# A fused attention and mixture-of-experts kernel: row destinations kept in a ring of their own, row buffers refilled after the scaling, and an end stage without GpSimd

## Chip, cores and metric

The kernel runs on one core of one Trainium2 chip. The metric is device time in microseconds (us) of one execution; lower is better. A core has five engines that run their own instruction streams: TensorE (PE), VectorE (DVE), ScalarE (ACT), GpSimd (POOL) and SyncE (SP). They meet only at semaphores.

## The reference

The input x holds 2 x 1024 tokens of width 128. Two blocks follow each other, each with a layer norm before and after it and its input added at the end:

```python
x = x + _layernorm(attn(_layernorm(x)))          # 16 heads of width 8, 4 key/value groups, softmax
x = x + _layernorm(ffn(_layernorm(x)))

# ffn, per token row of xf (2048 x 128):
shared = silu(xf @ sg) * (xf @ su) @ sd
top_idx, gates = ...                              # 4 of 32 experts, from the 4 best of 8 groups
capacity = int(2048 / 32 * 4 * 1.25)              # 320 rows per expert
buf[e, p] = xf[token]                             # the tokens that chose expert e, in order
h = silu(buf @ wg[e]) * (buf @ wu[e])             # 128 -> 256
out_e = h @ wd[e]                                 # 256 -> 128
routed[token] += out_e[e, p] * gate
return shared + routed
```

## The kernel before, in words

**Stages.** Attention runs over four quarters of 512 tokens (TensorE and ScalarE, about 30 to 310 us of the span). Beside it, one quarter behind, VectorE routes the tokens and GpSimd scatters each token's normed row, its gate and its destination into `slots_dram` with indirect DMAs (L473). A short stage computes the shared expert. Then comes the expert stage, then the end stage.

**Expert stage.** The 32 experts are worked in 16 pairs (`EPAIRS`). A pair has 640 rows (`SLOTS`) in five tiles of 128 (`SC` = 5). A row has 130 words (`ROW`): 128 of data, the gate in word `D`, and in word `D + 1` the row of `routed_dram` to which the result goes. Per pair k:

- SyncE loads weights (`load_up`, L384 and L385; `load_down`, L388) and the rows (`load_rows`, L395 and L396, four DMAs) into rings of four buffers, `wgu_s`, `wd_s` and `xin`.
- TensorE turns the rows (`turn_rows`, L888), multiplies by the up weights (`up`, L901, 16 products per pair in two halves `ab`) and by the down weights (`down`, L920, 24 products into banks 6 and 7).
- ScalarE copies the turned rows (L625) and applies silu (L633).
- VectorE multiplies gate and up halves (`gated`, L1300) and scales the results by the gates out of `xin` into `yo`, a ring of two (`results`, L1308 and L1310). The end of L1310 raises `y_ready`.
- GpSimd sends the five result tiles to `routed_dram`, five indirect DMAs (L482), whose destinations it reads out of `xin`. Their landing raises `y_sent[k % 4]`.

The order on each engine is written out by hand. TensorE's is: `up(k, 0)`, `turn_rows(k + 1)`, `down(k - 1)`, `up(k, 1)`. VectorE's is: `gated(k, 0)`, `results(k - 1)`, `gated(k, 1)`. SyncE works through one queue in order; for pair k from 4 on:

```python
                sp.wait_ge(ex_psum, 4 * (k - WR + 1))
                load_up(k, k % WR)
                sp.wait_ge(y_psum, k - WR + 1)
                load_down(k, k % WR)
                sp.wait_ge(y_sent[k % XR], 16 * SC * (k // XR))
                load_rows(k, k % XR)
```

So buffer k % 4 of `xin` is loaded again when the sends of pair k - 4 have landed. `results(k)` also waits on `y_sent` of pair k - 2, since `yo` has two buffers.

**End stage.** When all sends have landed, SyncE loads the 8192 routed rows back in four chunks of 1 MB (L416, `back[c]`, four rows per token). Per chunk, VectorE adds rows 0 and 1 of each token (`add_first_pair`, L1322), GpSimd adds rows 2 and 3 (`add_second_pair`, L489), and TensorE sums the shared result and both sums in a bank of PSUM by products with the identity (L939, then L942 and L944). VectorE takes mean and variance (L961, L964), adds epsilon (L1331); ScalarE takes the root (L650); VectorE inverts it (L1333) and makes the shift (L1334); ScalarE normalizes (L653); GpSimd adds the input (L498); SyncE stores the chunk (L419).

Of the kernel before, what the change touches and what calls it, by code (L numbers as in the profile page):

```python
# [7 lines left out]
I32 = mybir.dt.int32  # L8
# [39 lines left out]
ROW = D + 2  # L48
# [12 lines left out]
def build(nc, x, Wq, Wk, Wv, Wo, gcent, ecent, ebias, wg, wu, wd, sg, su, sd, out):  # L61
    with ExitStack() as ctx:
# [124 lines left out]
        hg = xnT[:, :, 0:CAP]  # L187
        hT = later(ER, 2, HC, CAP)
        yo = later(ER, SC, D)
        fin = attT[:].rearrange("p c (t d) -> p c t d", d=D)  # L190

        back = [home.rearrange("p (t j d) -> p t j d", j=TOPK, d=D)
# [92 lines left out]
        y_sent = [sem(f"y_sent{r}") for r in range(XR)]  # L285
        back_loaded = [sem(f"back_loaded{c}") for c in range(CHUNKS)]
        first_pair = sem("first_pair")
        second_pair = sem("second_pair")
        sum_psum = sem("sum_psum")
        var2_ready = sem("var2_ready")  # L290
        std2_ready = sem("std2_ready")
        rstd2_ready = sem("rstd2_ready")
        normed2_ready = sem("normed2_ready")
# [15 lines left out]
        def _(sp):  # L309
# [95 lines left out]
            for k in range(WR, EPAIRS):  # L405
                sp.wait_ge(ex_psum, 4 * (k - WR + 1))
                load_up(k, k % WR)
                sp.wait_ge(y_psum, k - WR + 1)
                load_down(k, k % WR)
                sp.wait_ge(y_sent[k % XR], 16 * SC * (k // XR))  # L410
                load_rows(k, k % XR)

            for r in range(XR):
# [10 lines left out]
        def _(pool):  # L424
# [54 lines left out]
            for k in range(EPAIRS):  # L479
                pool.wait_ge(y_ready, k + 1)  # L480
                for c in range(SC):
                    gp.indirect_dma_start(out=routed_dram[:, :],  # L482
                                          out_offset=bass.IndirectOffsetOnAxis(ap=xin[:, k % XR, c, D + 1:ROW].bitcast(U32), axis=0),
                                          in_=yo[:, k % ER, c, :], in_offset=None,
                                          bounds_check=TOK * TOPK - 1, oob_is_err=False).then_inc(y_sent[k % XR], 16)
            def add_second_pair(c):

                pool.wait_ge(back_loaded[c], 16)
                gp.tensor_tensor(back[c][:, :, 2, :], back[c][:, :, 2, :], back[c][:, :, 3, :], ALU.add).then_inc(second_pair, 1)  # L489

            add_second_pair(0)
            add_second_pair(1)
            for c in range(CHUNKS):
                if c + 2 < CHUNKS:
                    add_second_pair(c + 2)

                pool.wait_ge(normed2_ready, c + 1)
                gp.tensor_tensor(fin[:, c], fin[:, c], xs[:, c * CT:(c + 1) * CT, :], ALU.add).then_inc(fin_ready, 1)  # L498


        @block.scalar
        def _(act):
# [143 lines left out]
            pair(EPAIRS - 1, 1, more=False)  # L646

            for c in range(CHUNKS):
                act.wait_ge(var2_ready, c + 1)
                sc.activation(std[:], var[:], ACT.Sqrt).then_inc(std2_ready, 1)  # L650
                act.wait_ge(rstd2_ready, c + 1)
                for t in range(CT):
                    last = sc.activation(fin[:, c, t, :], banks[:, c, t * D:(t + 1) * D], ACT.Identity,  # L653
                                         scale=rstd2[:, c, t:t + 1], bias=minus2[:, c, t:t + 1])
                last.then_inc(normed2_ready, 1)
# [3 lines left out]
        def _(pe):  # L659
# [280 lines left out]
            for c in range(CHUNKS):  # L940
                pe.wait_ge(first_pair, c + 1)
                te.matmul(banks[:, c, :], ident[:], back[c][:, :, 0, :], start=False, stop=False)  # L942
                pe.wait_ge(second_pair, c + 1)
                te.matmul(banks[:, c, :], ident[:], back[c][:, :, 2, :], start=False, stop=True).then_inc(sum_psum, 1)  # L944


        @block.vector
        def _(dve):
# [354 lines left out]
            def results(k, r, first=False):  # L1303

                dve.wait_ge(y_psum, k + 1)
                if not first:
                    dve.wait_ge(y_sent[(r + 2) % XR], 16 * SC * ((k - 2 - (r + 2) % XR) // XR + 1))
                ve.tensor_tensor(yo[:, r % ER, 0:CT, :], banks[:, 6, :].rearrange("p (c d) -> p c d", d=D),  # L1308
                                 xin[:, r, 0:CT, D:D + 1].broadcast_to([P, CT, D]), ALU.mult)
                ve.tensor_scalar(yo[:, r % ER, CT, :], banks[:, 7, 0:D], xin[:, r, CT, D:D + 1], None, ALU.mult).then_inc(y_ready, 1)  # L1310
# [9 lines left out]
            def add_first_pair(c):  # L1320
                dve.wait_ge(back_loaded[c], 16)
                ve.tensor_tensor(back[c][:, :, 0, :], back[c][:, :, 0, :], back[c][:, :, 1, :], ALU.add).then_inc(first_pair, 1)  # L1322

            add_first_pair(0)
            for c in range(CHUNKS):
                if c + 1 < CHUNKS:
                    add_first_pair(c + 1)
                dve.wait_ge(sum_psum, c + 1)
                total = banks[:, c, :].rearrange("p (t d) -> p t d", d=D)
                moments(lambda t: total[:, t, :])  # L1330
                ve.tensor_scalar(var[:], mv[:, :, 1], EPS, None, ALU.add).then_inc(var2_ready, 1)  # L1331
                dve.wait_ge(std2_ready, c + 1)
                link(ve.reciprocal(rstd2[:, c, :], std[:]))  # L1333
                ve.scalar_tensor_tensor(out=minus2[:, c, :], in0=mv[:, :, 0], scalar=-1.0, in1=rstd2[:, c, :],  # L1334
                                        op0=ALU.mult, op1=ALU.mult).then_inc(rstd2_ready, 1)


# [20 lines left out]
```

## Time and profile before

| what | us |
|---|---|
| median of 3 runs | 544.8 |
| lowest and highest of the 3 | 543.32, 547.52 |
| the profiled execution, its own time | 548.18 |
| span of the profiled execution, first to last instruction | 546.4 |
| busy in the span: PE, DVE, ACT, POOL | 465.4, 202.0, 326.1, 168.8 |

The profile is one execution. Its rows give a start in us from the start of the span, a duration, the engine and the line; times without a unit are us. In a timeline row, what stands in square brackets is how long the engine was idle before the row, and what ended that. The profiled execution took 548.18, which is 3.4 more than the median of the three runs and 0.7 more than the highest of them; 1.8 of it lie around the span.

### The profile page before, as it was taken

Reading aid. Unit: us, or ns where it says so; the run is one execution under the profiler, and the core shown is the slowest. Engines: PE = TensorE matmul, PEld = TensorE weight load, DVE = VectorE, ACT = ScalarE, POOL = GpSimd, SP = SyncE. Lnnn points to the kernel's source line nnn. Section 1 sums busy time; section 2 is a strip of 40 time slices with the busy share of each in tenths; the row PEclk is TensorE's granted clock in tenths of the full one; section 3 lists DMA queues with packets and bytes.
Section 4 is the critical chain, followed back from the end, with each engine's and each line's share of the span. In section 5 each row is a group of like instructions: output and inputs, shape, how many; then the busy total and the mean of one; then the engine's idle time right before and its main releaser. Section 6 shows DMA issues by size and latency. Waiting matters only on the chain.

```text
span 546.4 us, 7961 instructions
## 1 busy us (share of the span) xinstructions
PE 465.4 (85%) x2661; PEld 204.0 (37%) x2661; DVE 202.0 (37%) x729; ACT 326.1 (60%) x413; POOL 168.8 (31%) x196
## 2 busy tenths in 40 slices
PE   3859999999999999999999857929999898999160
PEld 1412222242322323223232234517767575776020
DVE  4730200027650276502765177203343332333072
ACT  2747999989899898998989733203332222222022
POOL 4000000000207202072020742720654656557352
PEclk9957999999999999999999987868999999999786
DMA  3367699400001000010000260032344546430351
GB/s 103 96 143 182 137 291 376 147 1 2 0 2 55 24 0 0 0 54 22 0 0 1 66 216 1 15 81 78 114 124 139 166 143 187 139 115 22 125 211 58
DMA packets 50230, 49.68 MB, mean 91 GB/s; under 512 B 6263, under 2 KB 42367, under 8 KB 50202
## 3 DMA queue, kind: packets, MB, share of 16 engines
q1 hardware_dynamic: 45594, 43.22, 27.5%
q0 software_dynamic: 4608, 6.11, 3.5%
q8 instruction: 15, 0.25, 0.2%
q14 instruction: 13, 0.11, 0.1%
HBM read 29.64 MB, written 22.82 MB: 96 GB/s over the span
## 4 chain that ended last, share of the span: by engine, by line
PE 63%; DMA 9%; issue 8%; DVE 8%; POOL 5%; ACT 3%; SPq 2%; POOLq 0%; ACTq 0%; DVEq 0%
PE banks L743 23%; PE banks L728 23%; PE banks L901 5%; PE banks L920 5%; POOL routed_dram L482 3%; DMA region<-slots_dram 3%; DMA routed_dram<-region 3%; POOL slots_dram L473 2%; ACT probs L577 2%; PE banks L888 2%; PE banks L778 1%; SPq L395 1%; DMA probs<-routed_dram 1%; DMA kst<-ksplit 1%; PE banks L804 1%
## 5 line engine op out<-in xcount | busy, mean ns | idle before, releaser
L577 ACT ACTIVATE probs<-banks 128x1024 f32<-128x1024 f32 x256 | 248.4, 1021 | 32.1 <-PE banks L728 29.7
L728 PE MATMUL banks<-region,kst 75*128 (+1 forms) x512 | 140.8, 391 | 7.3 <-DMA kst<-ksplit 5.4
L743 PE MATMUL banks<-probs,vst 128*32 128x512 f32 x1024 | 139.0, 615 | 1.5 <-ACT probs L577 1.3
L482 POOL DMA_INDIRECT routed_dram<-region x80 | 77.7, 971 | 74.5 <-DVE region L1310 54.7
L728 PEld LDWEIGHTS banks<-region,kst 75*128 (+1 forms) x512 | 40.3, 99 | 145.8 <-issue 121.8
L473 POOL DMA_INDIRECT slots_dram<-rows,slot_u x64 | 62.5, 976 | 78.5 <-DVE slot_u L1249 60.3
L901 PE MATMUL banks<-region 128*128 128x320 f32 x256 | 77.6, 447 | 1.8 <-ACT region L625 0.9
L633 ACT ACTIVATE xnT<-banks 128x320 f32<-128x320 f32 x64 | 28.0, 437 | 83.3 <-PE banks L901 82.3
L1114 DVE COPY attT<-banks 128x512 f32<-128x512 f32 x16 | 11.1, 692 | 138.6 <-PE banks L743 138.6
L462 POOL COPY xfT<-xfTq 128x512 f32<-128x512 f32 x4 | 2.4, 610 | 193.7 <-DVE xfTq L1182 186.8
L901 PEld LDWEIGHTS banks<-region 128*128 128x128 f32 x256 | 47.0, 195 | 25.6 <-issue 10.6
L1300 DVE TENSOR_TENSOR region<-xnT,banks 128x320 f32<-128x320 f32 x64 | 31.3, 488 | 61.4 <-ACT xnT L633 61.4
L920 PE MATMUL banks<-region 128*128 128x128 f32 (+1 forms) x384 | 43.8, 283 | 1.1 <-issue 1.1
L743 PEld LDWEIGHTS banks<-probs,vst 128*32 128x32 f32 x1024 | 20.3, 108 | 53.9 <-ACT probs L577 36.1
L920 PEld LDWEIGHTS banks<-region 128*128 128x128 f32 (+1 forms) x384 | 37.8, 173 | 6.4 <-issue 4.3
L1308 DVE TENSOR_TENSOR region<-banks,region 128x512 f32<-128x512 f32 x16 | 11.1, 692 | 44.3 <-PE banks L920 44.3
L888 PE MATMUL banks<-ident,region 128*128 128x128 f32 x80 | 13.0, 298 | 16.9 <-DMA region<-slots_dram 16.9
L625 ACT COPY region<-banks 128x640 f32<-128x640 f32 x16 | 11.1, 692 | 21.5 <-PE banks L888 21.0
L852 PE MATMUL banks<-xfT,sgu 128*128 128x512 f32 x32 | 19.2, 754 | 3.0 <-DVE attT L1284 3.0
L888 PEld LDWEIGHTS banks<-ident,region 128*128 128x128 f32 x80 | 9.8, 152 | 23.0 <-DMA region<-slots_dram 12.5
L650 ACT ACTIVATE std<-var 128x4 f32<-128x4 f32 x4 | 0.8, 205 | 26.7 <-DVE var L1331 26.7
L942 PE MATMUL banks<-probs,ident 128*128 128x512 f32 x4 | 3.2, 893 | 14.2 <-DVE probs L1322 14.2
(179 smaller groups left out, 345.5 us busy)
## 6 DMA issues: line engine op xcount, KB each, us to landing
slots_dram<-blank SPq DMA_DIRECT2D x16, 325.0 KB, 8.7
region<-slots_dram SPq DMA_DIRECT2D x32, 130.0 KB, 2.3
routed_dram<-zeros SPq DMA_DIRECT2D x16, 256.0 KB, 8.1
region<-L_ffn_wg_dram SPq DMA_DIRECT2D x16, 256.0 KB
region<-L_ffn_wu_dram SPq DMA_DIRECT2D x16, 256.0 KB
region<-L_ffn_wd_dram SPq DMA_DIRECT2D x16, 256.0 KB, 4.0
region<-qsplit SPq DMA_DIRECT2D x9, 384.0 KB
probs<-routed_dram SPq DMA_DIRECT2D x2, 1024.0 KB, 7.7
```

Of the source, the lines that this page charges most:

```text
L473: gp.indirect_dma_start(out=slots_dram[:, :], out_offset=bass.IndirectOffsetOnAxis(ap=slot_u[:, q, k:k + 1], axis=0), in_=rows[:, t, j, :] ...
L482: gp.indirect_dma_start(out=routed_dram[:, :], out_offset=bass.IndirectOffsetOnAxis(ap=xin[:, k % XR, c, D + 1:ROW].bitcast(U32), axis=0), ...
L577: sc.activation(probs[:, p % PBUFS, :], banks[:, s:s + 2, :].rearrange("p a n -> p (a n)"), ACT.Exp, scale=SCALE).then_inc(exp_done, 1)
L625: sc.copy(xinT[:, r % ER, :], banks[:, 0:2, :].rearrange("p a n -> p (a n)")[:, 0:SLOTS]).then_inc(xinT_ready, 1)
L633: sc.activation(hg[:, h, :], banks[:, 2 + 2 * h, 0:CAP], ACT.Silu).then_inc(ex_silu, 1)
L728: last = te.matmul(banks[:, 2 * ring_of(p) + j, :], kst[:, ds((q // 2) * (2 * GROUPS * CH) + (kt // CT * GROUPS + g) * CH + kt % CT * P, P ...
L743: mm = te.matmul(banks[32 * hh:32 * hh + VW, PV_BANK, :], vst[:, g % 2, kt, :], probs[:, (p - 1 + hh // 2) % PBUFS, hh % 2 * CH:(hh % 2 + ...
L852: last = te.matmul(banks[:, 2 * h + k, :], sgu[:, k, h * P:(h + 1) * P], xfT[:, c * CH:(c + 1) * CH], start=True, stop=True)
L888: last = te.transpose(banks[:, c // CT, c % CT * P:(c % CT + 1) * P], xin[:, r, c, 0:D], ident[:])
L901: last = te.matmul(banks[:, 2 + 2 * h + m, 0:CAP], wgu_s[:, r % WR, m, ab, h * P:(h + 1) * P], tok, start=True, stop=True)
L920: last = te.matmul(banks[at:at + n, 6 + c // CT, c % CT * P:(c % CT + 1) * P], hT[:, r % ER, ab, h, s0:s0 + n], wd_s[:, r % WR, ab, h, :], ...
L1300: ve.tensor_tensor(hT[:, r % ER, ab, h], hg[:, h, :], banks[:, 3 + 2 * h, 0:CAP], ALU.mult).then_inc(ex_h, 1)
```

## The change

Four edits, in the expert stage and the end stage.

1. A new ring `yrow` of four buffers holds the destinations. In `results`, VectorE first copies word `D + 1` of the pair's 640 rows (128 x 5 words) from `xin` to `yrow`, and GpSimd's sends read their destinations there.
2. SyncE's wait before `load_rows` is now on `y_ready` of pair k - 4 (the scaling is done), not on `y_sent` (the sends have landed).
3. GpSimd has no work after its last send. TensorE adds rows 2 and 3 of each token with a product each, so three products per chunk in place of two. VectorE adds the input, chunk by chunk, each one turn later (`add_input`).
4. ScalarE's root takes the variance out of `mv` and epsilon as its bias, so VectorE's add of epsilon is gone.

```diff
+        yrow = later(XR, SC)
...
                 load_down(k, k % WR)
-                sp.wait_ge(y_sent[k % XR], 16 * SC * (k // XR))
+                sp.wait_ge(y_ready, k - XR + 1)
                 load_rows(k, k % XR)
...
                     gp.indirect_dma_start(out=routed_dram[:, :],
-                                          out_offset=bass.IndirectOffsetOnAxis(ap=xin[:, k % XR, c, D + 1:ROW].bitcast(U32), axis=0),
+                                          out_offset=bass.IndirectOffsetOnAxis(ap=yrow[:, k % XR, c:c + 1].bitcast(U32), axis=0),
...
-            def add_second_pair(c):
-
-                pool.wait_ge(back_loaded[c], 16)
-                gp.tensor_tensor(back[c][:, :, 2, :], back[c][:, :, 2, :], back[c][:, :, 3, :], ALU.add).then_inc(second_pair, 1)
...
-                pool.wait_ge(normed2_ready, c + 1)
-                gp.tensor_tensor(fin[:, c], fin[:, c], xs[:, c * CT:(c + 1) * CT, :], ALU.add).then_inc(fin_ready, 1)
...
-                act.wait_ge(var2_ready, c + 1)
-                sc.activation(std[:], var[:], ACT.Sqrt).then_inc(std2_ready, 1)
+                act.wait_ge(mv2_ready, c + 1)
+                sc.activation(std[:], mv[:, :, 1], ACT.Sqrt, bias=eps_s[:, 0:1]).then_inc(std2_ready, 1)
...
                 te.matmul(banks[:, c, :], ident[:], back[c][:, :, 0, :], start=False, stop=False)
-                pe.wait_ge(second_pair, c + 1)
-                te.matmul(banks[:, c, :], ident[:], back[c][:, :, 2, :], start=False, stop=True).then_inc(sum_psum, 1)
+                te.matmul(banks[:, c, :], ident[:], back[c][:, :, 2, :], start=False, stop=False)
+                te.matmul(banks[:, c, :], ident[:], back[c][:, :, 3, :], start=False, stop=True).then_inc(sum_psum, 1)
...
                     dve.wait_ge(y_sent[(r + 2) % XR], 16 * SC * ((k - 2 - (r + 2) % XR) // XR + 1))
+                ve.tensor_copy(yrow[:, r, :].bitcast(I32), xin[:, r, :, D + 1].bitcast(I32))
...
+            def add_input(c):
+
+                dve.wait_ge(normed2_ready, c + 1)
+                ve.tensor_tensor(fin[:, c], fin[:, c], xs[:, c * CT:(c + 1) * CT, :], ALU.add).then_inc(fin_ready, 1)
+
...
-                moments(lambda t: total[:, t, :])
-                ve.tensor_scalar(var[:], mv[:, :, 1], EPS, None, ALU.add).then_inc(var2_ready, 1)
+                for t in range(CT):
+                    last = ve.bn_stats(stats[:, t, :], total[:, t, :])
+                link(last)
+                if c:
+                    dve.wait_ge(rstd2_ready, c)
+                for t in range(CT):
+                    last = ve.bn_aggr(mv[:, t, :], stats[:, t, :])
+                last.then_inc(mv2_ready, 1)
+                if c:
+                    add_input(c - 1)
                 dve.wait_ge(std2_ready, c + 1)
...
+            add_input(CHUNKS - 1)
```

On SyncE, one turn of the refill in the expert stage stood like this before (`region` is the tensor out of which all these rings are cut; line numbers are those of the kernel before):

```order
L384 DMA region<-L_ffn_wg_dram 128x2x256 [waits ex_psum]
L385 DMA region<-L_ffn_wu_dram 128x2x256
L388 DMA region<-L_ffn_wd_dram 128x4x128 [waits y_psum]
L395 DMA region<-slots_dram 128x260 [waits y_sent0]
L396 DMA region<-slots_dram 64x130
L395 DMA region<-slots_dram 128x260
L396 DMA region<-slots_dram 64x130
```

And now:

```order
L384 DMA region<-L_ffn_wg_dram 128x2x256 [waits ex_psum]
L385 DMA region<-L_ffn_wu_dram 128x2x256
L388 DMA region<-L_ffn_wd_dram 128x4x128 [waits y_psum]
L395 DMA region<-slots_dram 128x260 [waits y_ready]
L396 DMA region<-slots_dram 64x130
L395 DMA region<-slots_dram 128x260
L396 DMA region<-slots_dram 64x130
```

The seven DMAs keep their order; only what the first load of rows waits for is another.

On VectorE, one pair of the expert stage stood like this before (`xnT` is where silu's result lies; `banks` is PSUM):

```order
L1300 TENSOR_TENSOR region<-xnT,banks 128x320 [waits ex_silu,y_psum]
L1300 TENSOR_TENSOR region<-xnT,banks 128x320 [waits ex_silu]
L1308 TENSOR_TENSOR region<-banks,region 128x512 [waits y_sent1,y_psum]
L1310 TENSOR_SCALAR region<-banks,region 128x128
L1300 TENSOR_TENSOR region<-xnT,banks 128x320 [waits ex_silu] x2
```

And now (line numbers of the changed kernel: L1287 is `gated`, L1295 the new copy, L1296 and L1298 the scaling):

```order
L1287 TENSOR_TENSOR region<-xnT,banks 128x320 [waits ex_silu,y_psum]
L1287 TENSOR_TENSOR region<-xnT,banks 128x320 [waits ex_silu]
L1295 COPY region<-region 128x5 [waits y_sent1,y_psum]
L1296 TENSOR_TENSOR region<-banks,region 128x512
L1298 TENSOR_SCALAR region<-banks,region 128x128
L1287 TENSOR_TENSOR region<-xnT,banks 128x320 [waits ex_silu] x2
```

The copy stands ahead of the scaling and has taken over its two waits.

On VectorE, a middle chunk of the end stage stood like this before (`attT` holds the normalized chunk, `xs` the input):

```order
L1322 TENSOR_TENSOR probs<-probs 128x4x128 [waits back_loaded2]
L961 BN_STATS stats<-banks 128x6 [waits sum_psum]
L961 BN_STATS stats<-banks 128x6 x3
L964 BN_AGGR mv<-stats 128x2 [waits dve_chain]
L964 BN_AGGR mv<-stats 128x2 x3
L1331 TENSOR_SCALAR var<-mv 128x4 [waits dve_chain]
L1333 RECIPROCAL rstd<-std 128x4 [waits std2_ready]
L1334 SCALAR_TENSOR_TENSOR minus<-mv,rstd 128x4 [waits dve_chain]
```

And now (L1310 is `add_first_pair`, L1315 `add_input` of the chunk before):

```order
L1310 TENSOR_TENSOR probs<-probs 128x4x128 [waits back_loaded2]
L1324 BN_STATS stats<-banks 128x6 [waits sum_psum]
L1324 BN_STATS stats<-banks 128x6 x3
L1329 BN_AGGR mv<-stats 128x2 [waits rstd2_ready,dve_chain]
L1329 BN_AGGR mv<-stats 128x2 x3
L1315 TENSOR_TENSOR attT<-attT,xs 128x512 [waits normed2_ready]
L1334 RECIPROCAL rstd<-std 128x4 [waits std2_ready]
L1335 SCALAR_TENSOR_TENSOR minus<-mv,rstd 128x4 [waits dve_chain]
```

The small add of epsilon has gone; in its place, between the variance and the inversion, stands the input's add of the chunk before, which waits for ScalarE's normalization of that chunk.

## Rows read from the trace of the kernel before

**Rows 1.** Waits of SyncE's queue, 364 to 546.4: total us, times, longest

```profile
SPq L395 <- DMA routed_dram<-region: 62.5, 12, 8.7
```

**Rows 2.** Waits of TensorE, 372 to 500: total us, times, longest

```profile
PE banks L888 <- DMA region<-slots_dram: 7.8, 7, 1.8
```

**Rows 3.** The chain that ended last, one refill: start, us, what

```profile
387.30 2.23 DMA routed_dram<-region
...
391.06 2.25 DMA region<-slots_dram
393.35 0.77 PE banks L888 x5
```

**Rows 4.** Timeline of TensorE, expert stage, the down products of three pairs

```profile
377.70 2.73 PE L920 MATMUL banks<-region 128*128 128x128 f32 x24
...
385.43 2.73 PE L920 MATMUL banks<-region 128*128 128x128 f32 x24
...
487.74 2.73 PE L920 MATMUL banks<-region 128*128 128x128 f32 x24
```

**Rows 5.** Timeline of VectorE, expert stage, the first pair's results

```profile
380.47 0.69 DVE L1308 TENSOR_TENSOR region<-banks,region 128x512 f32<-128x512 f32 x1 [2.16 <-PE banks L920]
381.08 0.34 DVE L1310 TENSOR_SCALAR region<-banks,region 128x128 f32<-128x128 f32 x1
...
382.02 0.49 DVE L1300 TENSOR_TENSOR region<-xnT,banks 128x320 f32<-128x320 f32 x1 [0.60 <-ACT xnT L633]
```

**Rows 6.** Timeline of GpSimd, expert stage, first burst and the next one's start

```profile
382.20 0.97 POOL L482 DMA_INDIRECT routed_dram<-region  x1 [22.60 <-DVE region L1310]
...
387.30 0.97 POOL L482 DMA_INDIRECT routed_dram<-region  x1 [0.30 <-issue]
...
389.93 0.97 POOL L482 DMA_INDIRECT routed_dram<-region  x1 [1.65 <-DVE region L1310]
```

**Rows 7.** Timeline of the routing stage, VectorE copies and GpSimd sends beside them

```profile
158.97 0.18 DVE L1235 COPY rows<-dest_id 128x16 int32 x1
...
175.32 1.07 POOL L473 DMA_INDIRECT slots_dram<-rows,slot_u  x1 [0.30 <-issue]
...
243.94 0.28 DVE L1109 COPY vst<-vals 128x256 f32 x1
...
243.70 0.97 POOL L473 DMA_INDIRECT slots_dram<-rows,slot_u  x1 [0.30 <-issue]
```

**Rows 8.** Timeline of the end stage, all engines

```profile
519.30 2.08 PE L942 MATMUL banks<-probs,ident 128*128 128x512 f32 x2 [12.15 <-DVE probs L1322]
...
521.17 1.83 PE L944 MATMUL banks<-probs,ident 128*128 128x512 f32 x2
...
522.83 1.02 PE L942 MATMUL banks<-region,ident 128*128 128x512 f32 x2
523.03 0.89 DVE L961 BATCH_NORM_STATS2 stats<-banks 128x6 f32<-128x128 f32 x4 [0.98 <-PE banks L944]
...
524.37 1.07 DVE L1331 TENSOR_SCALAR var<-mv 128x4 f32<-128x4 f32 x1
...
525.72 0.18 DVE L1333 RECIPROCAL rstd<-std 128x4 f32<-128x4 f32 x1 [0.27 <-ACT std L650]
...
526.01 0.69 DVE L1322 TENSOR_TENSOR probs<-probs 128x512 f32<-128x512 f32 x1
526.13 1.51 ACT L653 ACTIVATE attT<-banks,minus,rstd 128x128 f32<-128x128 f32 x4 [0.44 <-DVE minus L1334]
...
535.02 0.17 DVE L1331 TENSOR_SCALAR var<-mv 128x4 f32<-128x4 f32 x1
...
538.29 1.26 POOL L498 TENSOR_TENSOR attT<-attT,xs 128x512 f32<-128x512 f32 x1 [1.64 <-ACT attT L653]
```

**Rows 9.** Windows: length, PE, PEld, DVE, ACT, POOL busy, PEclk, DMA share, GB/s

```profile
521.00:523.00 2.00, 2.00 (x4) 0.79 (x3) 0.69 (x1) 0.00 (x0) 1.59 (x1) 0.55 1.03 387
...
526.00:526.50 0.50, 0.00 (x0) 0.00 (x0) 0.50 (x2) 0.37 (x2) 0.00 (x0) 1.00 0.08 29
```

More of the change, by code:

```diff
@@ L287, in build @@
         first_pair = sem("first_pair")
-        second_pair = sem("second_pair")
         sum_psum = sem("sum_psum")
-        var2_ready = sem("var2_ready")
+        mv2_ready = sem("mv2_ready")
         std2_ready = sem("std2_ready")
@@ L482, in _ @@
                     gp.indirect_dma_start(out=routed_dram[:, :],
-                                          out_offset=bass.IndirectOffsetOnAxis(ap=xin[:, k % XR, c, D + 1:ROW].bitcast(U32), axis=0),
+                                          out_offset=bass.IndirectOffsetOnAxis(ap=yrow[:, k % XR, c:c + 1].bitcast(U32), axis=0),
                                           in_=yo[:, k % ER, c, :], in_offset=None,
                                           bounds_check=TOK * TOPK - 1, oob_is_err=False).then_inc(y_sent[k % XR], 16)
-            def add_second_pair(c):
-                pool.wait_ge(back_loaded[c], 16)
-                gp.tensor_tensor(back[c][:, :, 2, :], back[c][:, :, 2, :], back[c][:, :, 3, :], ALU.add).then_inc(second_pair, 1)
[L491 to L495, printed above, removed]
-                pool.wait_ge(normed2_ready, c + 1)
-                gp.tensor_tensor(fin[:, c], fin[:, c], xs[:, c * CT:(c + 1) * CT, :], ALU.add).then_inc(fin_ready, 1)
         @block.scalar
```

## The prediction

> **What bounds the kernel now.** I read the page first (where the busy engines are), then the waits, the chain of work that ended last, and the timelines of the two stages that the change touches. Attention and routing are untouched, so only the time from the first down products at 377.70 on can move.
>
> In the expert stage the longest wait of SyncE's queue is the one ahead of the row loads: 62.5 us in 12 waits, all 12 refills, ended by the sends' landing [rows 1]. That wait costs nothing by itself; what it does to TensorE counts. TensorE stood before `turn_rows` seven times for 7.8 us in all, each time for the rows [rows 2]. One refill shows why: pair 0's last send was issued at 387.30 and landed at 389.53; the last load of rows was issued at 391.06 and landed at 393.31, and TensorE's turn started at 393.35 [rows 3]. Between two pairs without a wait, down products start 7.73 apart (377.70 and 385.43). From 377.70 to 487.74 there are 13 steps in 110.04, so 8.46 on average [rows 4]. The difference is what the stage could win.
>
> In the end stage VectorE, ScalarE, TensorE and GpSimd pass each chunk around. The reader is to see two oddities there: VectorE's add of epsilon takes 1.07 in chunk 0 and 0.17 in chunk 3 with the same 128 x 4 words, and the last thing computed is GpSimd's add, which ends at 539.55 [rows 8].
>
> **The expert stage.** The refill now starts at `y_ready`. For pair 0 that is 381.08 + 0.34 = 381.42 [rows 5], 8.1 ahead of the landing at 389.53. From the end of the wait to landed rows it took 393.31 - 389.53 = 3.8 [rows 3]; so pair 4's rows would lie there at 385.2. TensorE asks for them just ahead of the down products of pair 2, at 377.70 + 2 x 7.73 - 0.8 (the turn) = 392.4. Slack: 7.2, nearly twice what the loads take. So I take all 13 steps at 7.73: 100.5 in place of 110.04, a gain of **9.55**. Ends: nothing, if something else holds the rows; 9.55 is also the most, since 7.73 is TensorE's own row without a wait.
>
> What is late next, and behind what: SyncE's wait on `y_ready` has the next pair's weights queued behind it, and is now met about 1 us after `y_psum`, for which the queue waits anyway; so weights come earlier, never later. GpSimd needs 0.78 from `y_ready` to its first send, then 1.275 per send (387.30 - 382.20 over four), so 6.4 per burst; it was free 1.35 ahead of the next burst at a step of 7.73 [rows 6]. That is the closest limit after TensorE. The wait on `y_sent` of pair k - 2 stays: those sends landed 8.1 after their `y_ready`, while the next use of that buffer comes 15.46 - 0.95 = 14.5 after it.
>
> The copy of the destinations: a copy of 16 words per lane took 0.18 [rows 7], five words should not take more; I take 0.15. VectorE stood idle for 0.60 after the scaling, until ScalarE's silu came [rows 5], so the copy is hidden there; without that cover it would be 14 x 0.15 = 2. On the path it lies once, ahead of the last burst: 0.15. No row shows such a copy beside a send for these rings. From below 0 (GpSimd needs nothing of it); from above 0.97, if it had to wait out a send. The nearest rows are the copy at 243.94, which lay inside a send from 243.70 and took its usual 0.28, with the send at its usual 0.97, and one copy at whose end a send took 1.07 [rows 7]. I take the first.
>
> The Trainium skill ("SBUF — State Buffer", section "Who interferes with whom") says that a copy from SBUF to SBUF can take the port pair that VectorE shares with GpSimd, and that the later of the two then stands still for the other's whole instruction. The add of epsilon agrees: 1.07 beside a GpSimd add, 0.17 alone. The copy at 243.94 beside a send does not. By the rule, the last burst would come up to 0.97 later and the sum would be 0.8 smaller.
>
> **The end stage.** Times on the clock of before. TensorE's products of chunk 0 start at 519.30; two take 2.08 and 1.83 with a granted clock of 0.55 up to 523, mostly the lower level (1.2 GHz), and the next ones take 1.02 [rows 8, 9]. The third product of chunk 0 follows the others at once: I take 1.02, so the statistics start at 523.03 + 1.02 = 524.05. From there VectorE's program order sets the pace [rows 8]:
> - chunk 0: statistics and aggregation 1.34 (523.03 to 524.37), then 0.69 through root, inversion and shift (525.44 to 526.13): 526.08. The add of epsilon, 1.07, is gone.
> - chunks 1 and 2, each: first pair 0.69, statistics and aggregation 1.34, the input's add 0.69 (as the first pair's, the same size), inversion and shift 0.41 (525.72 to 526.13; the root, the other 0.28, runs beside the add): 3.13, so 532.34.
> - chunk 3: its first pair is added at 529.9, three products of 1.02 end at 532.96 (a wait of 0.6); 1.34, 0.69 and 0.41: 535.40; normalization 1.51, handover 0.03, last add 0.69: 537.6.
>
> Before it was 539.55: a gain of **1.9**. The loads of the routed rows don't bind: from 526 on the DMA engines were nearly idle (share 0.08, after 1.03) [rows 9], and the last chunk is first used at 529.2. The new wait, of the input's add on ScalarE's normalization, has the same engine's inversion queued behind it, and ScalarE waits for that; it costs nothing while ScalarE (0.69 and 1.51 of a step of 3.13) is done in time. From below: with every product at 1.83, chunk 0 loses 0.8 more and chunk 3 2.4 more, so -1.3. From above: all adds of the input but the last hidden, 2 more, so +3.9.
>
> **Sum.** 9.55 + 1.9 - 0.15 = 11.3. Against the profiled execution's own 548.18 that gives 536.9. The median is 3.4 lower, and three runs differ by 4.2. If the 3.4 lie elsewhere, the median falls to 533.5; if they are stall that the change removes, a median run can only lose 7.9, which gives 536.9. Landings of the sends, which make the stall, vary from refill to refill, so neither end is excluded; I take the middle, **535**.
>
> **Rivals.**
> - *The rows stay late* (the wait removed was hidden by another). The rows now share the DMA engines with weights and sends, and queue behind the weights. If each refill keeps half its stall, the stage gains 4.8 and the whole 4.8 + 1.9 - 0.15 = 6.5, half of the 3.4 taken off: 540. For it: loads come in a denser stretch. Against: 7.2 of slack. Chance 0.10.
> - *VectorE becomes the bound of the end stage.* It takes over four adds, and TensorE a third product. If the products stay at 1.83, the end loses 1.3 and the whole is 535 + 3.2 = 538. For it: the clock at 0.55 [rows 9]. Against: the 1.02 from 522.83 on. Chance 0.14.
> - *Slower.* Place: VectorE's copy ahead of the scaling. If it must wait out a send (0.97) and stretches each send to 1.07, the burst of one pair holds the next pair's results, and burst and results run in turn: 0.97 + 0.95 (scaling) + 0.78 + 5 x 1.07 + 4 x 0.30 = 9.25 per pair. It decides from 8.46 + 1.9 / 13 = 8.6 per pair on. Price: 13 x (9.25 - 8.46) = 10.3, less 1.9: 544.8 + 8.4 = 553. This is the skill's rule at its worst. For it: the 1.07 of the add of epsilon. Against: the copy at 243.94 [rows 7], and that a burst is over by the time of the next copy, 0.1 to 0.3 either way. Chance 0.03.
> - *The change doesn't do what it says*: SyncE reaches the row loads no earlier, because its waits for `ex_psum` or `y_psum` come as late as the sends did. The order on TensorE puts both ahead of `y_ready`, so 0.03; only the end's 1.9 is left, 543.
>
> **How the numbers follow.** The forecast has the rest, 0.70: 531 to 538.5, from the ends of 3.4 (533.5 and 536.9) and of the end stage (2 more, 3.2 less, taken in part). The range of 531 to 541 adds the second rival and the first. A measurement of this kernel can tell about 1% from no change, so 539.4 and 550.2 are the bounds. Faster by over 1%: the forecast and the second rival nearly whole (0.82) and 0.04 of the first: 0.86. Within 1%: the rest of the first, the fourth, a little of the others: 0.11. Slower: 0.03.
>
> **What would show it.** Right: no wait of TensorE for `slots_dram` after the first pair; down products 7.73 apart throughout, some 9.5 sooner at the last pairs; SyncE's row loads about 4 after the start of the down products; a copy of about 0.15 with VectorE's idle time shrunk, the bursts' sends still 1.275 apart; the end stage from the first sum to the last add about 13.5 long, with 3.1 per chunk on VectorE. Wrong: rows that land within 1 of the turn; sends that stretch; products of the end stage at 1.8; or a copy near 1.

## The result, and the profile after

The changed kernel takes **528.98** (median of four runs, 528.15 to 530.98) against 545.81 of the kernel before (four runs, 543.32 to 547.52); the ratio is 0.970 with an interval of 0.966 to 0.974. The span of the profiled execution fell from 546.4 to 526.4. The forecast was 535.0 with a range of 531 to 541: the direction and the two mechanisms held, and the time came out 2.0 below the range.

The 20.0 of the span divide like this, each boundary being a row of the two timelines (before, after):

| stretch | before | after | less by |
|---|---|---|---|
| start to the first down products | 377.70 | 373.12 | 4.58 |
| 13 steps of down products | 110.04 | 100.44 | 9.60 |
| last of these to the first load of routed rows | 25.38 | 25.52 | -0.14 |
| that load to the end of the last add | 26.43 | 24.57 | 1.86 |
| end of the last add to the end of the span | 6.85 | 2.75 | 4.10 |

The first stretch is code that the change does not touch; the other four are the change's, 15.4 together. The last one was in no term of the forecast.

**Expert stage.** TensorE's down products now start 7.73 apart throughout (timeline of the changed kernel; L907 is the old L920). The 14th stands at 473.56, where [rows 4] had 487.74:

```profile
373.12 2.73 PE L907 MATMUL banks<-region 128*128 128x128 f32 x24
...
380.85 2.73 PE L907 MATMUL banks<-region 128*128 128x128 f32 x24
...
388.58 2.73 PE L907 MATMUL banks<-region 128*128 128x128 f32 x24
...
473.56 2.73 PE L907 MATMUL banks<-region 128*128 128x128 f32 x24
```

The waits of SyncE's queue, 364 to the end (total, times, longest), answer to [rows 1]. The row loads (L395) wait 8.1 in 12 refills where it was 62.5, and no longer for a DMA but for VectorE's scaling. Most of the waiting has gone one place up the queue, to the weights' wait for the down products (L388), which paces the refill now:

```profile
SPq L388 <- PE banks L907: 43.7, 12, 4.6
...
SPq L384 <- PE banks L888: 10.6, 12, 5.0
SPq L395 <- DVE region L1298: 8.1, 12, 0.7
```

TensorE's waits from 364 to 500 have a single entry, not for rows; the seven waits for `slots_dram` of [rows 2] are gone:

```profile
PE banks L907 <- issue: 1.1, 1, 1.1
```

On the other engines (timeline of the changed kernel, the third pair) the copy L1295 takes 0.18, and VectorE still stands idle for 0.53 afterwards, where it was 0.60 [rows 5]. The first load of rows is issued at 392.40, which is 3.8 after the start of the pair's down products. Between the last send of a burst and the first of the next GpSimd stands idle for 1.61, where [rows 6] had 1.65:

```profile
390.55 0.98 POOL L482 DMA_INDIRECT routed_dram<-region  x1 [0.30 <-issue]
...
391.35 0.18 DVE L1295 COPY region<-region 128x5 int32<-128x5 int32 x1 [2.16 <-PE banks L907]
391.43 0.68 DVE L1296 TENSOR_TENSOR region<-banks,region 128x512 f32<-128x512 f32 x1
392.03 0.34 DVE L1298 TENSOR_SCALAR region<-banks,region 128x128 f32<-128x128 f32 x1
392.40 0.34 SPq L395 DMA_DIRECT2D region<-slots_dram  x1
...
392.89 0.49 DVE L1287 TENSOR_TENSOR region<-xnT,banks 128x320 f32<-128x320 f32 x1 [0.53 <-ACT xnT L620]
...
393.14 0.98 POOL L482 DMA_INDIRECT routed_dram<-region  x1 [1.61 <-DVE region L1298]
```

**End stage.** The timeline that answers to [rows 8]: chunk 0's products (L929 to L931), the statistics (L1324) and the last add of the input (L1315).

```profile
505.31 2.07 PE L929 MATMUL banks<-probs,ident 128*128 128x512 f32 x2 [12.36 <-DVE probs L1310]
...
507.18 1.91 PE L930 MATMUL banks<-probs,ident 128*128 128x512 f32 x2
...
508.89 1.92 PE L931 MATMUL banks<-probs,ident 128*128 128x512 f32 x2
...
510.59 1.18 PE L929 MATMUL banks<-region,ident 128*128 128x512 f32 x2
...
510.84 0.89 DVE L1324 BATCH_NORM_STATS2 stats<-banks 128x6 f32<-128x128 f32 x4 [2.73 <-PE banks L931]
...
513.53 0.89 DVE L1324 BATCH_NORM_STATS2 stats<-banks 128x6 f32<-128x128 f32 x4
...
516.42 0.89 DVE L1324 BATCH_NORM_STATS2 stats<-banks 128x6 f32<-128x128 f32 x4
...
519.23 0.89 DVE L1324 BATCH_NORM_STATS2 stats<-banks 128x6 f32<-128x128 f32 x4 [0.64 <-PE banks L931]
...
522.96 0.69 DVE L1315 TENSOR_TENSOR attT<-attT,xs 128x512 f32<-128x512 f32 x1 [1.57 <-ACT attT L640]
```

All three products of chunk 0 ran at the lower level (2.07, 1.91, 1.92, with a granted clock of 0.50 to 0.53 from 505 to 511; 1.00 from there on), so its statistics start 5.53 after the first product, where the forecast had 4.75. The chunks then follow at 2.69, 2.89 and 2.81; for the last two of these its sum had 3.13 and 3.06. VectorE's rows start up to 0.1 before the one ahead has ended. From the first product to the end of the last add both come to the same: 18.3 forecast, 18.34 measured.

**The tail.** After the last add the span goes on. The chain of the kernel before has GpSimd's queue at L62 as its last piece, though only up to the end of the add, 539.55 (start, duration, what):

```profile
535.39 1.26 POOL attT L498
536.65 1.60 issue
538.25 1.30 POOLq L62
```

L62 is where the program closes. Its instructions in the kernel before (durations in ns, then first and last start in us) show a DRAIN on GpSimd's queue that lies from 538.3 to 546.2, while SyncE, whose last store is the kernel's last work, came to its own at 542.0 and waited (the waits of SyncE's queue have 4.3 at L62, and 0.2 in the changed kernel):

```profile
L62 POOLq DRAIN  x1: 7922/7922/7922, 538.3 to 538.3; - x1
L62 SPq DRAIN  x1: 13/13/13, 542.0 to 542.0; - x1
L62 POOLq EVENT_SEMAPHORE  x2: 17/17/17, 546.2 to 546.3; - x2
```

The 7.92 begin with GpSimd's last add of 1.26 and end 6.66 after it. In the changed kernel the same row starts at 493.2, while the last sends are still to come (the last one from 496.84 to 497.82), and is over at 504.4, again 6.6 after GpSimd's last work and before the first product of the end stage; SyncE's comes at 526.1 and the program closes with it:

```profile
L62 POOLq DRAIN  x1: 11237/11237/11237, 493.2 to 493.2; - x1
L62 SPq DRAIN  x1: 13/13/13, 526.1 to 526.1; - x1
```

**The first stretch.** Windows at the start of attention (length, PE, PEld, DVE, ACT, POOL busy, PEclk, DMA share, GB/s), first of the kernel before, then of the changed one:

```profile
40.00:44.00 4.00, 4.00 (x14) 0.79 (x13) 0.00 (x0) 1.94 (x2) 0.00 (x0) 0.50 0.42 106
44.00:48.00 4.00, 4.00 (x15) 0.64 (x12) 0.00 (x0) 2.19 (x3) 0.00 (x0) 0.50 1.05 200
48.00:52.00 4.00, 4.00 (x25) 0.93 (x24) 0.00 (x0) 3.60 (x4) 0.00 (x0) 0.96 0.82 218
```

```profile
36.00:40.00 4.00, 4.00 (x15) 0.67 (x13) 0.00 (x0) 2.38 (x4) 0.00 (x0) 0.52 0.62 144
40.00:44.00 4.00, 4.00 (x26) 0.93 (x24) 0.00 (x0) 3.84 (x5) 0.00 (x0) 1.00 0.54 130
```

TensorE worked without a pause in both, at the lower level (1.2 GHz, granted 0.50) until about 48 in the one and about 40 in the other. Another 0.56 lies ahead of that: the first exponential of attention starts at 34.98 in the one and at 34.42 in the other. With the same code, both are a matter of the single execution; `after_again` below tests it.

### The profile page after: what moved, and what is told of

The parts are those of the page before. It is cut to its first block, busy times and chain, and to the rows that moved or that the text cites. A ratio compares the mean times of both kernels' runs of the same rounds, so it can differ in the third digit from the quotient of the medians.

```text
span 526.4 us, 7988 instructions
## 1 busy us (share of the span) xinstructions
PE 463.3 (88%) x2669; PEld 205.5 (39%) x2669; DVE 200.9 (38%) x745; ACT 326.3 (62%) x413; POOL 158.5 (30%) x188
## 4 chain that ended last, share of the span: by engine, by line
PE 76%; DVE 6%; issue 5%; DMA 4%; ACT 4%; POOL 3%; SPq 1%; POOLq 0%; ACTq 0%
PE banks L730 24%; PE banks L715 23%; PE banks L888 14%; PE banks L907 7%; POOL slots_dram L473 2%; PE banks L875 2%; ACT probs L564 2%; PE banks L765 1%; DMA probs<-routed_dram 1%; POOL routed_dram L482 1%; DMA kst<-ksplit 1%; PE banks L929 1%; PE banks L778 1%; DMA ksplit<-kparts 1%; PE banks L931 1%
## 5 line engine op out<-in xcount | busy, mean ns | idle before, releaser
L715 PE MATMUL banks<-region,kst 75*128 (+1 forms) x512 | 138.8, 387 | 7.5 <-DMA kst<-ksplit 5.5
L730 PE MATMUL banks<-probs,vst 128*32 128x512 f32 x1024 | 137.2, 608 | 1.5 <-ACT probs L564 1.3
L1287 DVE TENSOR_TENSOR region<-xnT,banks 128x320 f32<-128x320 f32 x64 | 31.3, 489 | 60.4 <-ACT xnT L620 60.4
L907 PE MATMUL banks<-region 128*128 128x128 f32 (+1 forms) x384 | 43.8, 283 | 1.1 <-issue 1.1
L907 PEld LDWEIGHTS banks<-region 128*128 128x128 f32 (+1 forms) x384 | 37.8, 173 | 6.4 <-issue 4.3
L839 PE MATMUL banks<-xfT,sgu 128*128 128x512 f32 x32 | 20.4, 796 | 3.0 <-DVE attT L1271 3.0
L637 ACT ACTIVATE std<-mv,eps_s 128x4 f32<-128x4 f32 x4 | 1.2, 297 | 26.2 <-DVE mv L1329 26.2
L1295 DVE COPY region<-region 128x5 int32<-128x5 int32 x16 | 2.8, 174 | 34.8 <-PE banks L907 34.8
L1138 DVE RECIPROCAL rden<-banks 128x16 f32<-128x16 f32 x16 | 4.1, 256 | 29.1 <-PE banks L765 29.1
```

The lines of the kernel that those rows point to most:

```text
L715: last = te.matmul(banks[:, 2 * ring_of(p) + j, :], kst[:, ds((q // 2) * (2 * GROUPS * CH) + (kt // CT * GROUPS + g) * CH + kt % CT * P, P ...
L730: mm = te.matmul(banks[32 * hh:32 * hh + VW, PV_BANK, :], vst[:, g % 2, kt, :], probs[:, (p - 1 + hh // 2) % PBUFS, hh % 2 * CH:(hh % 2 + ...
L839: last = te.matmul(banks[:, 2 * h + k, :], sgu[:, k, h * P:(h + 1) * P], xfT[:, c * CH:(c + 1) * CH], start=True, stop=True)
L907: last = te.matmul(banks[at:at + n, 6 + c // CT, c % CT * P:(c % CT + 1) * P], hT[:, r % ER, ab, h, s0:s0 + n], wd_s[:, r % WR, ab, h, :], ...
L1287: ve.tensor_tensor(hT[:, r % ER, ab, h], hg[:, h, :], banks[:, 3 + 2 * h, 0:CAP], ALU.mult).then_inc(ex_h, 1)
```

## The experiments

**The parts alone: `refill_only` and `end_only`.** The first is the kernel before with the first two edits, the second the changed kernel without them. Beside the ring and the copy, as in the change, it is the wait that differs (shown for `refill_only`):

```diff
-                sp.wait_ge(y_sent[k % XR], 16 * SC * (k // XR))
+                sp.wait_ge(y_ready, k - XR + 1)
```

> The kernel before with the ring of destinations and the earlier refill alone; the end stage is that of before, GpSimd's adds included. Theory (the change's gain is three separate terms: refill 9.6 us, end stage's chain 1.9, GpSimd's drain at the program's end 4.1): the 13 steps of the down products take 100.4, GpSimd's drain again ends last, some 6.7 after its last add, and the time is 545.8 - 9.5 = 536.3. Rival (all that exceeds the forecast's 11.3 came from the expert stage): 545.8 - 15 = 531 or less.

> The changed kernel with the refill put back behind the landing of the sends and the destinations read out of the row buffers; the end stage is the new one. Theory: 1.9 from the chain of the end stage and 4.1 from the drain, so 545.8 - 6.0 = 539.8, with 13 steps of the down products at about 110 and the last store, not GpSimd's drain, ending the span. Rival (the end stage gives the 1.9 of the forecast and nothing more): 543.9.

`refill_only` took 533.92 (533.78 to 537.05) against 543.57, ratio 0.984 (0.980 to 0.988): 9.65 less. Its 13 steps lie from 372.80 to 473.26, 100.46 as in the changed kernel. Its tail is that of the kernel before: the add, and a drain that outlasts SyncE's work (timeline, then the rows of L62):

```profile
524.11 1.26 POOL L499 TENSOR_TENSOR attT<-attT,xs 128x512 f32<-128x512 f32 x1 [1.64 <-ACT attT L654]
...
L62 POOLq DRAIN  x1: 7923/7923/7923, 524.1 to 524.1; - x1
...
L62 SPq DRAIN  x1: 13/13/13, 527.9 to 527.9; - x1
```

`end_only` took 537.21 (535.5 to 538.25), ratio 0.988 (0.984 to 0.991): 6.4 less, where the forecast's 1.9 alone would have left it near 541.7. From the end of its last add (533.08) to the end of the span (535.8) it took 2.7. From the first load (508.62) to the end of that add it took 24.46, where the kernel before had 26.43. So the end stage is worth 1.9 in the chain and some 4 in the tail, and the two parts alone sum to 16.0.

Its 13 steps, with the refill of before, took 107.86 and not the 110 expected:

```profile
375.30 2.73 PE L906 MATMUL banks<-region 128*128 128x128 f32 x24
...
483.16 2.73 PE L906 MATMUL banks<-region 128*128 128x128 f32 x24
```

So the stall that the refill removes is not the same in every execution: 9.60 against the profile of the kernel before, 7.4 against this one. The 9.65 between the medians, with an interval of 0.980 to 0.988, fits either.

**`late_gpsimd`: one word of work for GpSimd at the very end.**

```diff
+            pool.wait_ge(fin_ready, CHUNKS)
+            gp.memset(blank[:, 0, 0:1], 0.0)
```

> The changed kernel with one more instruction: GpSimd sets one word per lane to zero once the last chunk's input has been added. Theory (GpSimd's drain at the end starts with its last instruction and lasts some 6.6 us whatever that was): span ends some 6.8 after the last add in place of 2.75, so 529.0 + 4.1 = 533.1. Rival (the drain was long because GpSimd's adds ran up to the end, or because of VectorE's adds beside them): within 0.5 of the changed kernel, 529.

The tail did what the theory said. Timeline, then L62: the memset takes 0.10 after 26.33 of idleness, and GpSimd's drain ends 6.6 after it, past SyncE's:

```profile
528.46 0.69 DVE L1317 TENSOR_TENSOR attT<-attT,xs 128x512 f32<-128x512 f32 x1 [1.57 <-ACT attT L642]
529.21 0.10 POOL L487 MEMSET blank<- 128x1 f32 x1 [26.33 <-DVE attT L1317]
...
L62 POOLq DRAIN  x1: 6725/6725/6725, 529.2 to 529.2; - x1
L62 SPq DRAIN  x1: 13/13/13, 531.7 to 531.7; - x1
```

From the end of the last add (529.15) to the end of the span (536.2) it is 7.05, 4.3 more than in the changed kernel. The whole time was 537.83 (535.26 to 538.19), ratio 0.988 (0.985 to 0.991), 4.7 above the forecast for it: in its profile the clock stood at 0.50 until 48 and the first down products came at 378.18, the lateness of the first stretch above. The size of the tail is read from the rows, not from the median.

**`pairs_on_gpsimd`: GpSimd works in the end stage, but not last.** Rows 2 and 3 are added by GpSimd again and the third product is dropped; the input stays with VectorE.

```diff
+            for c in range(CHUNKS):
+                pool.wait_ge(back_loaded[c], 16)
+                gp.tensor_tensor(back[c][:, :, 2, :], back[c][:, :, 2, :], back[c][:, :, 3, :], ALU.add).then_inc(second_pair, 1)
...
```

> The changed kernel with the sums of rows 2 and 3 back on GpSimd and two products per chunk on TensorE; VectorE still adds the input, so GpSimd's last add ends some 9 ahead of the last chunk. Theory (GpSimd's drain costs only where GpSimd works last): the drain is over before the last store, the span ends some 2.8 after the last add, and the time is within 1 of the changed kernel (the first chunk's third product of 1.9 goes, GpSimd's adds hold a small VectorE instruction or two for up to 1.1 each). Rival (any late GpSimd work costs the 4.1): 533.

528.08 (526.37 to 532.37), ratio 0.970 (0.964 to 0.976), the time of the changed kernel. The drain (L62) starts with GpSimd's last add and is over at 521.0, some 4 ahead of SyncE's:

```profile
L62 POOLq DRAIN  x1: 7925/7925/7925, 513.0 to 513.0; - x1
...
L62 SPq DRAIN  x1: 13/13/13, 525.1 to 525.1; - x1
```

So it is not work on GpSimd that costs the 4.1, but GpSimd being last. Its adds have a price of their own, since they run beside VectorE's (timeline: VectorE's add of the input, 0.66 elsewhere, takes 1.38 here):

```profile
513.04 1.26 POOL L489 TENSOR_TENSOR region<-region 128x512 f32<-128x512 f32 x1 [1.39 <-DMA region<-routed_dram]
...
513.47 1.38 DVE L1319 TENSOR_TENSOR attT<-attT,xs 128x512 f32<-128x512 f32 x1
```

The third product on TensorE had the higher price. From the first load (499.27) to the end of the last add (522.62) this run took 23.35, where the changed kernel took 24.57, and its first statistics start 3.82 after the first product in place of 5.53. So it was not the move of the sums of rows 2 and 3 off GpSimd that made the end shorter.

**`drain_alone`, `drain_1`, `drain_16`: what the drain waits for.** Three small kernels that compute nothing of the reference and store zeros: a memset on GpSimd as the last work, after no, one and sixteen indirect DMAs of 128 rows, all landed before the memset.

> A program that computes nothing of the reference: VectorE sets a tile to zero, SyncE stores it over the output, and GpSimd sets one word per lane to zero once the stores have landed. No indirect DMA is in it. Theory A (GpSimd's drain at the end is a fixed cost of any program in which it works last): the drain ends 6.6 us after that instruction, as in the kernels with 144 indirect DMAs. Theory B (it is the price of GpSimd having issued indirect DMAs): under 2 us.

> drain_alone with one indirect DMA of 128 rows from GpSimd into a scratch tensor, landed before the last instruction. Theory B1 (having issued any indirect DMA makes the drain 6.6 us): 6.6 after the last instruction. Theory B2 (the drain grows with their number, 6.6 / 144 = 0.05 each): about 0.2.

> drain_alone with sixteen such indirect DMAs, all landed before the last instruction. Theory B1: 6.6 after the last instruction, as with one. Theory B2: 0.16 + 16 x 0.045 = 0.9.

GpSimd's DRAIN row at L62 of the three, in this order:

```profile
L62 POOLq DRAIN  x1: 163/163/163, 6.6 to 6.6; - x1
```

```profile
L62 POOLq DRAIN  x1: 253/253/253, 6.9 to 6.9; - x1
```

```profile
L62 POOLq DRAIN  x1: 1492/1492/1492, 23.9 to 23.9; - x1
```

It is 0.09 for the first indirect DMA and (1.492 - 0.163) / 16 = 0.083 each for sixteen, though all had landed (one execution of each kernel). So the drain is no fixed price of GpSimd's last instruction, and it grows with the number of indirect DMAs, faster than the 0.045 each of theory B2. Its size in the large kernel is not settled: 144 of them at 0.083 would be 12, and 6.6 was measured; the 80 of the expert stage alone would be 6.6. No run told these apart.

**`copy_12`: the copy twelve times per pair.**

```diff
+                for s in range(11):
+                    ve.tensor_copy(spare[:, r, s, :].bitcast(I32), xin[:, r, :, D + 1].bitcast(I32))
```

> The changed kernel with eleven more copies of the destinations per pair, into a spare buffer that nobody reads, ahead of the scaling. It tells how much cover the one copy has. Theory (the copy is hidden by VectorE's idle time of 0.5 to 0.6 us after the scaling, and costs its issue, 0.08 to 0.17): the extra copies take 0.9 to 1.9, so a step grows from 7.73 to 8.1 to 9.1 and the time by 5 to 20. Rival (copies are held by GpSimd's sends): copies of near 1 us in the trace, sends longer than 1.0, and a step beyond 9.2.

531.53 (531.31 to 534.0), ratio 0.979 (0.976 to 0.982). A step became 7.89 (13 in 102.57), only 0.16 longer, less than either theory said. The timeline shows why: eleven copies take 0.87, 0.08 each, beside a send that keeps its 0.98, and VectorE's idle time covers most of it. Ahead of the last burst nothing covers them: from the last of the 13 steps to the first load of routed rows it took 26.53, 1.0 more than in the changed kernel. One pair:

```profile
399.42 0.98 POOL L483 DMA_INDIRECT routed_dram<-region  x1 [0.30 <-issue]
399.61 0.17 DVE L1296 COPY region<-region 128x5 int32<-128x5 int32 x1 [2.16 <-PE banks L908]
399.69 0.87 DVE L1298 COPY region<-region 128x5 int32<-128x5 int32 x11
```

The estimate for the extra copies was too dear. What stays is that twelve copies beside a send put nothing into lock step, so one does not.

**`after_again`: the changed kernel in more runs.**

> The changed kernel again, to see its spread beside the kernel before on one chip. In the two profiles so far that fell so (the kernel before and late_gpsimd) TensorE's granted clock stayed at the lower level until about 48 of the span, in the others until about 40, which makes some 4 us. Theory (that is chance of the execution and no part of the change): times of both kernels lie in two groups some 4 apart, and medians differ by 15.5, the sum of 9.6, 1.9 and 4.1 less 0.1. Rival (the change also moves the beginning): 19 or more between the lower groups.

530.53 (527.87 to 534.15, six runs) against 545.55 (542.47 to 548.8, eleven), ratio 0.974 (0.969 to 0.979). Both kernels fall in two groups: the changed one 527.9 to 528.4 at a mean granted clock of 0.95 and 532.7 to 534.2 at 0.937, the one before 542.5 to 545.6 at 0.941 or more and 546.4 to 548.8 at 0.935. The groups of the kernel before lie close together; their means are 3.5 apart, those of the changed kernel 5.1. The lower groups are 16.3 apart by their means, short of the rival's 19, and the medians 15.0, not 20. The mean clock alone doesn't sort the runs: beside `refill_only`, the kernel before took 543.3 and 543.5 at 0.938 and 0.936.

The profiles show two parts. The first exponential starts between 33.9 (`refill_only`) and 36.7 (`end_only`). From there to the first down products it took 338.3 to 338.9 in the six executions whose clock was up by 40 to 42 (the changed kernel twice, `refill_only`, `end_only`, `pairs_on_gpsimd`, `copy_12`), 342.7 and 342.6 where it stayed at 0.50 until 48 (the kernel before, `late_gpsimd`), and 343.9 where it stayed until 52 (`warm_end`). `late_gpsimd` and `warm_end` have the change in them, so the change alone doesn't make the clock rise early. Nor do the times suggest it: three of the six runs of the changed kernel lie in its lower group, and seven of the eleven of the kernel before.

**`warm_end`, `warm_all`, `warm_pairs`: products in TensorE's idle time.** Eleven products into an unused bank ahead of the end stage (`warm_end`); also five ahead of the attention's scores and nine ahead of the expert rows (`warm_all`); the same with thirteen at the end, and rows 2 and 3 added by GpSimd (`warm_pairs`).

```diff
+            for _ in range(11):
+                te.matmul(banks[:, 5, :], ident[:], shared[:, 0:CT, :].rearrange("p t d -> p (t d)"), start=True, stop=True)
```

> The changed kernel with eleven more products of 128 x 512 on TensorE, into a bank that nobody reads, while it waits for the routed rows. Theory (the first products of the end stage take 1.9 each only because TensorE stood idle before): they take about 1.0, the first chunk's sum comes 2.6 sooner, and the time falls by 2 to 2.6, to 526.5. Rival (the last loads or VectorE set the end stage, not the first sum): less than 1.

> warm_end with such products in two more places: nine ahead of the first rows of the expert stage, and five ahead of the first scores of attention. Theory: the first pair's products take 0.3 each in place of 0.57 (2.5 sooner), the first scores run at the upper level (3.5 to 7.5 sooner, and the two groups of times close up): 529 - 2.4 - 2.5 - 3.5 = 520.5 or less, with a smaller spread. Rival (the lower clock at the start of attention doesn't set its length, since ScalarE's exponentials do): 524.

> The products that keep TensorE busy in the three places of warm_all (thirteen in place of eleven at the end), with the sums of rows 2 and 3 on GpSimd as in pairs_on_gpsimd. Theory (the two gains add, since one takes a product per chunk from TensorE and the other its lower clock, and GpSimd still ends ahead of the last store): end stage from the first load to the end of the span 24 to 25 in place of 27.3, time 524 or 1 to 2 less than warm_all. Rival (GpSimd's adds hold VectorE's small instructions by what they save): as warm_all, 525.4.

`warm_end` took 531.39 (527.85 to 531.69), ratio 0.972 (0.967 to 0.977). Its timeline shows chunk 0's first product (here L931) at 1.12, where the changed kernel had 2.07; the other two took 1.02 in place of 1.91 and 1.92. From the first load (505.12) to the end of the span (529.9) it is 24.8 in place of 27.3:

```profile
511.28 1.12 PE L931 MATMUL banks<-probs,ident 128*128 128x512 f32 x2 [2.83 <-DVE probs L1312]
```

The late clock of its attention took that back in the profiled execution, and the median doesn't show the gain of 2 to 2.6 that was expected; only the rows of the end stage do. `warm_all` took 525.35 (523.75 to 530.8), ratio 0.964 (0.959 to 0.969), not the 520.5 expected. Its windows (columns as above) show the upper level from 36 on, but the five products last until 36.6 and the first exponential comes at 37.2 (34.4 in the changed kernel), and near the end the clock fell again:

```profile
36.00:40.00 4.00, 3.44 (x18) 0.85 (x16) 0.00 (x0) 2.75 (x4) 0.00 (x0) 1.00 0.63 144
...
506.00:509.00 3.00, 3.00 (x5) 1.08 (x5) 1.25 (x4) 0.00 (x0) 0.00 (x0) 0.63 1.05 401
```

`warm_pairs` kept the clock at the end (first load to the end of the span 24.2), yet took 525.36 (522.74 to 526.77), ratio 0.964 (0.959 to 0.970): no time beyond `warm_all` that these runs can tell. Both ratios lie below the changed kernel's 0.974 in `after_again`, but the intervals meet at 0.969 to 0.970.

## Why the prediction was right or wrong

- **The refill: right.** 9.55 forecast, 9.60 in the rows, 9.65 alone; against `end_only`, whose stall was shorter, it is 7.4. The rows were late because their buffer waited for the landing of sends that needed only its destination words. The rival of rows that stay late is refuted by TensorE's waits: none is left.
- **The copy: right.** 0.15 and hidden; it takes 0.17 to 0.18, the sends keep 0.98, and the stretch from the last of the 13 steps to the first load grew by 0.14. The slower rival needed copy and sends to hold each other up; twelve copies did not. The Trainium skill ("SBUF — State Buffer", section "Who interferes with whom") has a shared port pair behind such a stall. VectorE's add beside GpSimd's in `pairs_on_gpsimd`, 1.38 in place of 0.66, agrees with it; the copies of five words beside a send do not.
- **The chain of the end stage: the sum right, one term wrong.** 1.9 forecast, 1.86 measured. The term "the third product of chunk 0 follows the others at once: I take 1.02" failed: it took 1.92, because the clock had not risen by then (0.50 to 0.53), and the statistics came 0.78 later than forecast. VectorE's rows from there to the end, 13.55 forecast and 12.81 measured, gave 0.74 back. These were two errors that cancelled, so that the sum came out is luck. The rival of products that stay at 1.83 was half right, for chunk 0 alone; from chunk 1 on they took 1.02 to 1.18.
- **The tail: the step that failed.** The end stage was summed to the end of the last add, "Before it was 539.55: a gain of 1.9", and what follows was taken as unchanged, without a row for it. It was 6.85 and became 2.75. That GpSimd's drain set the end before, and no longer does, is shown by `late_gpsimd` (the drain back, 4.3 more), `refill_only` (the drain kept) and `pairs_on_gpsimd` (GpSimd at work but not last, nothing lost). The chain of the kernel before had its queue as the last piece, "POOLq L62", though not with its length. This missing term is 4.1, more than twice the rest of the end stage's gain.
- **The profiled execution's 3.4: taken half, at a cost of 1.5.** The forecast could not say whether they were stall that the change removes, and took "the middle". The rows have an excess of 4.58 in the first stretch, most of it from the late rise of the clock, which the change does not touch. How much of the 3.4 was longer stall (110.04 against 107.86 in `end_only`) is not settled. `refill_only` took 9.65 off the median (6.7 or more by its interval), where 9.55 - 3.4 = 6.15 would be left if all of it were stall; so the end at 533.5 was the better one, and the middle, 535, stood 1.5 above it. With the tail it would have been 529.4: 544.8 - 15.4, against 528.98 measured.

## What to carry to other kernels

A ring buffer is free when its last reader is done, and copying out the few words that a slow DMA still needs (here 5 of 650 words per lane, 0.18) can release it microseconds earlier. A sum for an end stage has to run to the end of the program: read which engine's closing row comes last, and keep an engine that issued many indirect DMAs from working last. When the one profiled execution is off the median, first look in the untouched stages for the excess, before sharing it out over the changed ones.

## What the runs showed of the hardware

- GpSimd's closing drain took 0.16 after no indirect DMA, 0.25 after one, 1.49 after sixteen, and 6.6 in this kernel with 144, even when GpSimd had been idle for 26 and everything had landed.
- At the start of attention the granted clock left the lower level (1.2 GHz) at about 40 in some executions and at 48 or 52 in others, with TensorE busy from 36 on in both. From the first exponential to the first down products it was 338.3 to 338.9 in the former and 342.6 to 343.9 in the latter.
- An accumulating product of 128x512 in the end stage took 1.8 to 2.1 with a granted clock of 0.50 to 0.55 and 1.02 to 1.12 at 1.00. TensorE had stood idle for 12.36 ahead of the slow ones; with that idle time filled (`warm_end`), the stage from the first load to the end of the span took 24.8 in place of 27.3.
- Short copies in a row cost VectorE 0.08 each, half of what a single one shows (0.17).
